# The two 32x32 mixing matrices of each batch: applied one after the other, or multiplied first and applied once

## The edit

The product of the two matrices of each batch is computed first: mat0 is transposed within its 32x32 blocks on VectorE and written as diag0, 12 matmuls of 32 columns multiply it with the split mat1 into a free bank (`zb_ps`), and VectorE builds diag01 from that bank. The split x0 is then multiplied by diag01 alone; x1 and its split no longer exist. `compose` stands on TensorE where the first mix stood, the one mix where the second stood, and the diagonals of the product are built in step 6 on VectorE, the biases in step 5.

```diff
-        diag1 = sb("diag1", [P, 2, GRP, P], f16)
+        mat0t = sb("mat0t", [P, GRP, C])
+        mat1s = sb("mat1s", [P, 2, GRP, C], f16)
+        diag01 = sb("diag01", [P, 2, GRP, P], f16)
         x0s = sb("x0s", [P, 2, GRP, T], f16)
-        x1s = sb("x1s", [P, 2, GRP, T], f16)
...
-            def mix0(b, fill=0):
-
+            def compose(b):
+
+                pe.wait_ge(s_mat1s, 2 * (b + 1))
                 pe.wait_ge(s_diag, 4 * (b + 1))
                 for g in range(GRP):
-                    if g == 2:
-                        keep_warm(fill)
-                    if g % 2 == 0:
-                        pe.wait_ge(x0lo_done, 2 * b + g // 2 + 1)
-                    last = three(pair_ps[g // 2][:, (g % 2) * T:(g % 2 + 1) * T], diag0[:, 0, g, :],
-                                 diag0[:, 1, g, :], x0s[:, 0, g, :], x0s[:, 1, g, :], True, True)
-                    if g % 2:
-                        last.then_inc(pe_x1, 1)
-
-            def mix1(b):
-
-                pe.wait_ge(x1lo_done, 2 * (b + 1))
-                pe.wait_ge(s_diag1, 4 * (b + 1))
+                    last = three(zb_ps[:, g * C:(g + 1) * C], diag0[:, 0, g, :], diag0[:, 1, g, :],
+                                 mat1s[:, 0, g, :], mat1s[:, 1, g, :], True, True)
+                last.then_inc(pe_mat01, 1)
+
+            def mix(b):
+
+                pe.wait_ge(x0lo_done, 2 * (b + 1))
+                pe.wait_ge(s_diag01, 4 * (b + 1))
                 for k in range(KT):
                     cut = slice(k * P, (k + 1) * P)
                     for g in range(GRP):
-                        last = three(pair_ps[k][:, g * P:(g + 1) * P], x1s[:, 0, g, cut], x1s[:, 1, g, cut],
-                                     diag1[:, 0, g, :], diag1[:, 1, g, :], True, True)
+                        last = three(pair_ps[k][:, g * P:(g + 1) * P], x0s[:, 0, g, cut], x0s[:, 1, g, cut],
+                                     diag01[:, 0, g, :], diag01[:, 1, g, :], True, True)
                     last.then_inc(pe_x2, 1)
...
                         out3(j - 1)
                     if m == 5 and not last_block:
                         if first:
-                            pe.wait_ge(s_t3f, 3)
+                            pe.wait_ge(s_t3f, 1)
                         else:
-                            pe.wait_ge(y_done, 2 * j)
-                        mix0(j + 1)
+                            pe.wait_ge(z3f_done, j)
+                        compose(j + 1)
                 if not last_block:
-                    mix1(j + 1)
+                    if first:
+                        pe.wait_ge(s_t3f, 3)
+                    else:
+                        pe.wait_ge(y_done, 2 * j)
+                    mix(j + 1)
                 if first:
                     pe.wait_ge(s_lo_pool, 1)
...
             pe.wait_ge(s_lo, N_A)
             keep_warm(14)
-            mix0(0, 2)
-            keep_warm(5)
-            mix1(0)
+            compose(0)
+            keep_warm(7)
+            mix(0)
             keep_warm(7)
             body(0, True, False)
...
-            def x1_hi(b):
-                for h in range(2):
-                    act.wait_ge(pe_x1, 2 * b + h + 1)
-                    half(x1s[:, 0, 2 * h:2 * h + 2, :].rearrange("p g t -> p (g t)"), pair_ps[h][:], INV
-                         ).then_inc(x1hi_done, 1)
...
-            def diagonal(mat, diag, his, done, b):
+            def diagonal(mat, scale, diag, his, done, b):
 
                 for q in range(BPG):
                     part = slice(q * C, (q + 1) * C)
-                    nc.vector.tensor_copy(diag[part, 0, :, part], mat[part]).then_inc(his, 1)
+                    tsc(diag[part, 0, :, part], mat[part], scale, None, ALU.mult).then_inc(his, 1)
                 for q in range(BPG):
                     part = slice(q * C, (q + 1) * C)
                     dve.wait_ge(his, 4 * b + q + 1)
-                    lo(diag[part, 1, :, part], mat[part], diag[part, 0, :, part]).then_inc(done, 1)
+                    lo(diag[part, 1, :, part], mat[part], diag[part, 0, :, part], scale).then_inc(done, 1)
 
             def diagonals0(b):
 
...
                 nc.vector.scalar_tensor_tensor(mat0[:], got0[:], WS, eye32[:].unsqueeze(1).to_broadcast([P, GRP, C]),
                                                ALU.mult, ALU.add).then_inc(s_mat0, 1)
                 dve.wait_ge(s_mat0, b + 1)
-                diagonal(mat0, diag0, s_hi0, s_diag, b)
+                nc.vector.transpose(mat0t[:].rearrange("p g c -> p (g c)"), mat0[:].rearrange("p g c -> p (g c)")
+                                    ).then_inc(s_mat0t, 1)
+                dve.wait_ge(s_mat0t, b + 1)
+                diagonal(mat0t[:], 1.0, diag0, s_hi0, s_diag, b)
 
             def picked1(b, ad):
 
-                after(dve, s_diag1, 4 * b)
+                after(dve, s_mat1s, 2 * b)
                 for a, mask, dst in zip(ad, (group_p, group_s), (w1_p, w1_s)):
                     nc.vector.tensor_tensor(dst[:], w1_tab[:, bass.ds(a, 1), :].to_broadcast([P, GRP, C]),
                                             mask[:, bass.ds(b, 1), :].rearrange("p i g -> p (i g)").unsqueeze(2)
                                             .to_broadcast([P, GRP, C]), ALU.mult).then_inc(s_w1s, 1)
                 dve.wait_ge(s_w1s, 2 * (b + 1))
                 nc.vector.tensor_tensor(mat1[:], w1_p[:], w1_s[:], ALU.add).then_inc(s_mat1, 1)
-
-            def diagonals1(b):
                 dve.wait_ge(s_mat1, b + 1)
-                diagonal(mat1, diag1, s_hi1, s_diag1, b)
+                nc.vector.tensor_copy(mat1s[:, 0], mat1[:]).then_inc(s_mat1s, 1)
+                dve.wait_ge(s_mat1s, 2 * b + 1)
+                lo(mat1s[:, 1], mat1[:], mat1s[:, 0]).then_inc(s_mat1s, 1)
+
+            def diagonals01(b):
+                dve.wait_ge(pe_mat01, b + 1)
+                diagonal(zb_ps[:, 0:P].rearrange("p (g c) -> p g c", c=C), INV, diag01, s_hi01, s_diag01, b)
 
             def x0_lo(b, halves=range(2)):
                 for h in halves:
                     dve.wait_ge(x0hi_done, 2 * b + h + 1)
                     cut = slice(2 * h, 2 * h + 2)
                     lo(x0s[:, 1, cut, :], x0[:, cut, :], x0s[:, 0, cut, :]).then_inc(x0lo_done, 1)
-
-            def x1_lo(b, halves=range(2)):
-                for h in halves:
-                    dve.wait_ge(x1hi_done, 2 * b + h + 1)
-                    his, los = (x1s[:, n, 2 * h:2 * h + 2, :].rearrange("p g t -> p (g t)") for n in range(2))
-                    lo(los, pair_ps[h][:], his, INV).then_inc(x1lo_done, 1)
...
                     if m == 4 and not last_block:
                         ad = adapters(dve, j + 1)
                         picked1(j + 1, ad)
-                        diagonals1(j + 1)
                     if m == 5 and not last_block:
-                        x1_lo(j + 1)
+                        biases(dve, j + 1, ad)
                     if m == 5 and first:
                         dve.wait_ge(s_lo, N_A + 1)
                         pick(ad0, add, add_blk, s_dblk)
...
                         dve.wait_ge(s_bdhi, j + 1)
                         lo(bd_blk[3 * Q:], bd_got[3 * Q:], bd_blk[3 * Q:], WS).then_inc(s_bdlo, 1)
                     if m == 6 and not last_block:
-                        biases(dve, j + 1, ad)
+                        diagonals01(j + 1)
                     if m == 3 and first:
                         dve.wait_ge(s_t3, 1)
...
             picked1(0, ad)
             dve.wait_ge(s_zero, 3 + NAD)
             diagonals0(0)
-            diagonals1(0)
             x0_lo(0, [0])
+            diagonals01(0)
             x0_lo(0, [1])
             up_lo(0, 2)
-            x1_lo(0, [0])
-            x1_lo(0, [1])
             x2_copy(0)
             x2_lo(0)
```

More of the change, by code:

```diff
@@ L200, in build @@
         s_vals, s_ident = sem("vals_done"), sem("identity_done")
-        s_diag1 = sem("diag1_built")
-        s_mat0, s_mat1, s_hi0, s_hi1 = sem("mat0_done"), sem("mat1_done"), sem("diag0_hi_done"), sem("diag1_hi_done")
+        s_diag01 = sem("diag01_built")
+        s_mat0, s_mat0t, s_mat1, s_mat1s = (sem(n) for n in (
+            "mat0_done", "mat0_transposed", "mat1_done", "mat1_split"))
+        s_hi0, s_hi01 = sem("diag0_hi_done"), sem("diag01_hi_done")
         s_edge, s_x0sp, s_ylast = sem("edge_batches_done"), sem("x0_last_group_loaded"), sem("last_group_stored")
@@ L206, in build @@
         s_ready = sem("gather_may_start")
[L207 to L210, removed]
+        pe_mat01, pe_x2, pe_z, pe_gate, pe_up, pe_zd, pe_d, pe_z3, pe_y = (sem(n) for n in (
+            "pe_mat01", "pe_x2", "pe_z", "pe_gate", "pe_up", "pe_zd", "pe_down", "pe_z3", "pe_y"))
+        x0hi_done, x0lo_done = sem("x0hi_done"), sem("x0lo_done")
         x2f_done, x2hi_done, x2lo_done = sem("x2f_done"), sem("x2hi_done"), sem("x2lo_done")
@@ L301, in _ @@
             nc.gpsimd.memset(diag0[:], 0.0).then_inc(s_zero, 1)
-            nc.gpsimd.memset(diag1[:], 0.0).then_inc(s_zero, 1)
```

(4 more changed lines are left out.)

## The computation

```python
# x (128, 32, 256); w0 = weights0[i0] and w1 = weights1[i1] are (128, 32, 32)
x = x + einsum('bct,bcd->bdt', x, w0)
x = x + einsum('bct,bcd->bdt', x, w1) + bias[i1][:, :, None]
gate, up = lora_linear(x, Wg, Ag, Bg, i1), lora_linear(x, Wu, Au, Bu, i1)   # 256 -> 1024
x = x + lora_linear(silu(gate) * up, Wd, Ad, Bd, i1)                        # 1024 -> 256
x = x + x @ W.T + scale[i3] * (x @ A[i3].T) @ Bm[i3].T
```

## The kernel as it stood

| | before |
|---|---|
| time, median of 3 runs | 442.51 us (440.49 to 443.8) |
| time of the profiled execution | 442.59 us |
| its span in the profile | 440.8 us |
| granted TensorE clock, mean | 0.984 of full speed |
| PE (TensorE matmul) busy | 395.0 us, 90% |
| DVE (VectorE) busy | 300.6 us, 68% |
| ACT (ScalarE) busy | 175.3 us, 40% |
| POOL (GpSimd) busy | 158.9 us, 36% |
| PE share of the chain that ended last | 82% |
| DVE share of that chain | 8% |

### Profiler output for the unedited kernel

The page is one execution under the profiler, slowest core; times in us unless marked ns, Lnnn a source line. Parts: engine busy times, 40 slices in busy tenths (PEclk is TensorE's granted clock), DMA queues, the critical chain, the costliest instruction groups (busy, mean ns, idle before and its releaser), DMA issues.

```text
span 440.8 us, 6298 instructions
## 1 busy us (share of the span) xinstructions
PE 395.0 (90%) x2122; PEld 239.8 (54%) x2122; DVE 300.6 (68%) x643; ACT 175.3 (40%) x295; POOL 158.9 (36%) x175
## 2 busy tenths in 40 slices
PE   0047699799999999999999999999999999999993
PEld 0014366346774576556754676457655675467542
DVE  6777979975688386847696569837784769652521
ACT  0081444335444345435433534434553543352411
POOL 3384944470017600653035501570065204300402
PEclk9996989999999999999999999999999999999998
DMA  7850100220004100411022100410040102100101
GB/s 182 253 156 5 49 2 1 68 71 25 0 2 150 34 24 0 127 32 49 0 81 75 52 0 0 155 42 12 0 139 21 48 0 103 54 0 0 49 0 48
DMA packets 17299, 23.22 MB, mean 53 GB/s; under 512 B 10056, under 2 KB 12360, under 8 KB 17160
## 3 DMA queue, kind: packets, MB, share of 16 engines
q0 software_dynamic: 6688, 18.10, 12.9%
q1 hardware_dynamic: 1816, 3.54, 2.2%
q10 hardware_dynamic: 8784, 1.44, 1.9%
HBM read 18.88 MB, written 4.19 MB: 52 GB/s over the span
## 4 chain that ended last, share of the span: by engine, by line
PE 82%; DVE 8%; ACTq 5%; issue 3%; ACT 1%; POOL 1%; DVEq 0%
PE bank L394 23%; PE bank L396 22%; PE bank L395 22%; PE bank L538 5%; PE bank L492 3%; PE bank L494 3%; ACTq L593 3%; DVE diag L722 1%; PE bank L477 1%; DVE diag L736 1%; PE bank L553 1%; POOL out_x L338 1%; DVE hf L862 1%; ACTq L589 1%; DVE hs L722 1%
## 5 line engine op out<-in xcount | busy, mean ns | idle before, releaser
L394 PE MATMUL bank<-x2s,wgu 128*128 128x512 f16 x256 | 97.6, 381 | 3.5 <-DVE wgu L723 1.7
L395 PE MATMUL bank<-x2s,wgu 128*128 128x512 f16 x256 | 97.0, 379 | 0.0
L396 PE MATMUL bank<-x2s,wgu 128*128 128x512 f16 x256 | 97.0, 379 | 0.0
L663 ACT ACTIVATE silu<-bank 128x512 f32<-128x512 f32 x64 | 38.1, 596 | 110.0 <-PE bank L492 109.6
L862 DVE SCALAR_TENSOR_TENSOR hf<-bank,silu 128x512 f32<-128x512 f32 x64 | 44.1, 689 | 44.1 <-ACT silu L663 33.3
L366 POOL COPY rows_b_blk<-rows_b 128x1 uint32 (+1 forms) x7 | 3.8, 547 | 145.8 <-issue 145.8
L338 POOL DMA_INDIRECT out_x<-y,rows_out x31 | 34.9, 1127 | 58.4 <-ACT y L585 44.9
L394 PEld LDWEIGHTS bank<-x2s,wgu 128*128 128x128 f16 x256 | 36.7, 144 | 24.8 <-ACT silu L663 3.4
L394 PE MATMUL bank<-hs,wdd 128*128 128x512 f16 x128 | 48.6, 380 | 0.6 <-DVE x2f L782 0.6
L395 PE MATMUL bank<-hs,wdd 128*128 128x512 f16 x128 | 48.5, 379 | 0.0
L396 PE MATMUL bank<-hs,wdd 128*128 128x512 f16 x128 | 48.5, 379 | 0.0
(11 more groups left out here) (200 smaller groups left out, 702.9 us busy)
## 6 DMA issues: line engine op xcount, KB each, us to landing
wgu_raw<-in_L_cond_Wg SPq DMA_DIRECT2D x2, 512.0 KB, 7.0
wgu_raw<-in_L_cond_Wu SPq DMA_DIRECT2D x2, 512.0 KB, 11.2
wd_raw<-in_L_cond_Wd SPq DMA_DIRECT2D x1, 1024.0 KB, 13.1
ad_raw<-in_L_cond_Ad ACTq DMA_DIRECT2D x1, 512.0 KB, 17.7
out_x<-y,rows_out POOLq DMA_INDIRECT x31, 2.5
got<-in_L_cond_weights,rows_blk POOLq DMA_INDIRECT x28
x<-in_x,rows_blk POOLq DMA_INDIRECT x28, 2.7
y<-in_L_cond_W ACTq DMA_DIRECT2D x1, 256.0 KB, 5.1
```

What stands on the lines that cost most here:

```text
L394: nc.tensor.matmul(ps, whi, vhi, start=start, stop=False)
L395: nc.tensor.matmul(ps, wlo, vhi, start=False, stop=False)
L396: return nc.tensor.matmul(ps, whi, vlo, start=False, stop=stop)
L663: nc.scalar.activation(silu[:, m % 2], gate_ps[m % 2][:], ACT.Silu, scale=INV).then_inc(silu_done, 1)
```

## Measured

The kernel now needs 3.4% more time.

The changed kernel takes 457.93 us (median of 4 runs, 454.57 to 459.2) against 442.78 us (4 runs, 440.49 to 443.8): 1.034 times the time before, 95% interval 1.027 to 1.041, or 15 us more. The profiled execution took 454.57 us, the quickest of the four, so its trace shows 12 of these 15 us.

What follows compares the result with a forecast made beforehand. TensorE, busy for 90% of the span, was taken as the bound. Two new waits less the matmul saving cost 2.05 us per block, 14.4 us over seven; less 2.0 us before the first block, 442.5 becomes 454.9 us, range 448 to 461.

Steps and rivals of the forecast that it cites:

- The wait ahead of the composition: Per block, TensorE starts composing near 218.7 instead of 217.58, since VectorE must still split mat1: 1.1 us lost.
- The wait ahead of the mix: Per block, the product's diagonals, built in step 6, are ready near 226.5 where TensorE was ready at 224.93: 1.6 us lost.
- The saving of the short matmuls: Per block on TensorE, 12 matmuls of 256 columns (1.31 us) give way to 12 of 32 (0.66 us): 0.65 us saved.
- The sum for a block: Two waits less the matmul saving, 1.1 + 1.6 - 0.65 = 2.05 us lost per block; seven blocks 14.4 us.
- Block 0: No term of its own: the loss of 2.05 us per block was taken times seven blocks.
- The prologue: Before the first block, VectorE loses x1 splits and waits (3.7 us) and gains some 1.7 us of work: 2.0 us saved.
- The total: Whole kernel: 442.5 + 14.4 - 2.0 = 454.9 us; 86% chance of slower by over 1%.
- The way to the other side: VectorE, freed in steps 4 and 5, comes early enough that neither wait arises: 436 us; 6% for faster by over 1%.

## Review

### Why the prediction was right, and where its terms were off

The forecast was 455 us (448 to 461); 457.93 us was measured. (A block of 16 batches goes through steps 0 to 7 of the dense part; the composition for the next block stands behind step 5 on TensorE, the mix behind step 7. A time such as 221.86 is one of a profile's timeline.) The frame of the forecast was that TensorE bounds the kernel, that the change saves it some matmul time, and that two new waits for VectorE cost more than that in each block.

**The main cause.** The kernel is slower because TensorE waits for VectorE twice in every steady block, 1.15 us ahead of the composition and 1.87 us ahead of the mix, since VectorE's program has the split of mat1 behind step 4's hidden-layer work and the product's diagonals behind step 6's. It is not the composing: with mat1 split in step 3 and the diagonals built in step 5, the same arithmetic took 434.21 us, 0.982 times the kernel before. With the first move alone it was 448.33 us, with the second alone 444.46 us.

**The wait ahead of the composition**, forecast as 1.1 us from the time when mat1 was ready before, is shown by the profile as 1.12 to 1.15 us in blocks 2 to 6. The cause was right. The forecast, however, counted from start to start, and so counted the wait costs 1.30 us, which is what a block gained when mat1 was split a step earlier. (The profile's idle time begins at the end of the last matmul, some 0.16 us after the next one could have started.) The 0.2 us between 1.1 and 1.30 are mostly the handover: from the end of the split (221.72) to the first matmul that reads it (221.86) pass 0.14 us, which the sum left out.

**The wait ahead of the mix**, forecast as 1.6 us, shows as 1.87 us, and from start to start it costs 2.02 us, which a block gained when the diagonals were built a step earlier. The chain was right: SiLU of step 6, product and split of the hidden layer, the small split of the down-projection weights, then the diagonals. Two things were missing from the size: the 0.27 us that four casts cost more when they read the bank that TensorE wrote (1.24 us) instead of an SBUF tile (0.97 us, the same instruction on mat0t), and 0.15 us of handover from the last subtraction (ended at 230.14) to the first matmul (230.29). In the kernel with the old arithmetic and the late diagonals, where the cast is from SBUF, the wait was 1.68 us.

**The saving of the short matmuls** was undersized: 0.66 us was taken for twelve matmuls of 32 columns, at the 55 ns of a 128-column matmul. They start 25 ns apart and take 0.31 us (221.86 to 222.17), so the saving was 1.0 us a block, not 0.65. The Trainium skill, page "TensorE: Matmul & The Clock Gate", section "Wait — 56ns, not 53.3ns?", gives about 25 ns as the least distance between two starts; this trace agrees. Worked out from its figure, the twelve would be estimated at 0.3 us.

**The sum for a block** was 2.05 us, and 2.23 us was measured: 1.30 + 2.02 - 1.00 = 2.32 us, less about 0.1 us. The last term lies in the down projection. Its 16 LoRA matmuls take 3.57 us to the next matmul before (226.27 to 229.84), 3.46 us in the changed kernel (231.62 to 235.08) and 3.68 us in the kernel with both moves (220.47 to 224.15). That is also why both moves save 0.87 us a block against the kernel before and not the full 1.0 us. What holds the matmuls up there was not traced. So the block came out near the forecast in part by luck: both waits were priced some 0.2 and 0.4 us too low, and the saving 0.35 us too low.

**Block 0** was counted like the others, and this step of the forecast failed: up to the composition of block 1 it cost 6.25 us more, in place of the 3.2 us that 1.1 + 1.6 + 1.1 - 0.65 make (block 0 with its two waits, and the first wait of block 1). TensorE stood for 6.85 us ahead of the composition, and then ran at half speed for 3.8 us. The trace of the changed kernel, TensorE and VectorE with GpSimd beside it:

```profile
53.23 4.11 POOL L352 TENSOR_TENSOR wdd<-wd_raw,wdd 128x2048 f16<-128x2048 f32 x1
...
53.63 4.26 DVE L715 TENSOR_TENSOR hs<-hf,hs 128x512 f16<-128x512 f32 x1
...
68.87 1.15 POOL L352 TENSOR_TENSOR w3t<-w_f,w3t 128x512 f16<-128x512 f32 x1
68.90 1.27 DVE L715 TENSOR_TENSOR mat1s<-mat,mat1s 128x128 f16<-128x128 f32 x1
...
70.27 0.18 PE L396 MATMUL bank<-mat1s,diag 128*128 128x32 f16 x1 [6.85 <-issue]
...
70.59 0.63 PE L396 MATMUL bank<-x2s,wgu 128*128 128x512 f16 x1
```

VectorE was late by then. A subtraction that elsewhere takes 0.68 us took 4.26 us beside a GpSimd subtraction of 4.11 us, and the split of mat1 itself took 1.27 us in place of 0.29 us beside another. How the lateness divides among such operations was not tested. They are not new either: the kernel before has subtractions of 3.90 and 2.31 us in block 0. What is new is that TensorE needs mat1 right there. The trace before already shows the price of that:

```profile
70.63 0.27 PE L394 MATMUL bank<-x0s,diag 128*128 128x256 f16 x1
...
73.35 0.29 DVE L759 TENSOR_TENSOR mat<-w_p,w_s 128x128 f32<-128x128 f32 x1
```

mat1 was ready at 73.64 us in block 0, and the first mix stood at 70.63 us. With the 0.55 us of the split that is a wait of 3.6 us, an estimate, where the forecast put the 1.1 us of a steady block. The profile calls the wait of 6.85 us "issue", but the composition started 0.1 us behind the end of the split of mat1. The kernel with that split one step earlier waited 1.77 us there, and then 5.45 us ahead of the mix of the same block: in block 0 the lateness of VectorE was paid at the next handover. With the diagonals a step earlier as well, the 1.77 us stayed and the mix did not wait at all.

**The prologue** was to save 2.0 us by the x1 splits that fall away. The changed kernel's profile starts the dense work 6.4 us earlier, but the three other kernels with the composition, whose prologue is the same program, start it at 44.75, 44.74 and 45.78 us, and the two with the old arithmetic at 47.42 and 46.23 us: means of 45.1 and 46.8, some 1.7 us earlier. That fits the 2.0 us, but it does not confirm them: executions of one and the same prologue lie up to 4.8 us apart (41.02 to 45.78). The other four and more microseconds of this trace are the luck of one execution, which was also the quickest of the four. That they are what separates its 454.57 us from the median of 457.93 us is likely, but the other three have no trace.

**The total.** In the trace, five steady blocks added 11.2 us, block 0 with the first wait of block 1 added 6.25 us, what follows the last composition 0.9 us, and the early start gave back 6.4 us: 11.9 us, where the forecast had 14.4 - 2.0 = 12.4 us. That the profiled 454.57 us falls on the forecast sum of 454.9 us is luck, since an early start covered a block 0 priced 3 us too low. The median is 3 us above the forecast, and inside its range.

**The way to the other side**, VectorE early enough that no wait arises (436 us), did not happen in the change as it stands: VectorE was freed of work in steps 4 and 5, and then idled for 1.00 us until the SiLU of step 6, where it had not idled before. It is what the two moves then brought about, at 434.21 us.

### What to carry to other kernels

When work is replaced, look up where its replacement stands in each engine's program, and what stands ahead of it there. The new operand of TensorE is ready when the last thing in front of it is done, and with TensorE as the bound each such wait counted in full here (the 1.15 and 1.87 us that the profile shows cost 1.30 and 2.02 us); the old order had been fitted to other operands. The reading is cheap: put the time at which the operand would be ready in the trace before beside the time at which its reader is ready, and do it for the first block as well as for a steady one (1.1 us against 6.85 us here). If the new work is cheaper and still late, look for idle time on the late engine further ahead (here 2.66 us, behind the split of x0) and for a neighbour that nobody needs yet (the biases), and exchange them before giving up the idea.

### What the runs showed of the hardware

- Twelve 128x128 by 128x32 float16 matmuls, each with its own weights, start 25 ns apart at the full clock (212.75, 212.78, 212.80 us); with 128 columns they start 56 ns apart (24 in 1.34 us), with 256 columns 109 ns (12 in 1.31 us). Loading 128x128 weights for each of them (0.10 us by the trace) does not show in the spacing.
- A VectorE subtraction with both inputs in SBUF, 128x512, took 4.26 us instead of 0.68 us beside a GpSimd subtraction of 128x2048 that took 4.11 us; the kernel with both moves shows the same pair, 4.26 beside 4.11 us. The VectorE product that started at 53.02 us, while the same GpSimd operation began, and reads one of its inputs from a bank of PSUM took its usual 0.68 us. The Trainium skill, page "SBUF — State Buffer", section "SBUF: two separate sides", has the two engines share a pair of ports as an exclusive lock, and a VectorE operation with two SBUF inputs among those that need it. This pair agrees: the subtraction ended 0.55 us behind the GpSimd operation (57.89 against 57.34 us). Not every pair of this trace does: a like subtraction that started at 50.07 us took 1.90 us and ended inside a GpSimd scaling that by the profile ran from 47.72 to 53.15 us.
- The granted clock was 0.88 in the changed kernel's stretch from 41.0 to 82.2 us, against 0.95 in the stretch of the kernel before from its first dense matmul to the same place. Behind the wait of 6.85 us matmuls of 512 columns started 0.43 us apart for 3.8 us, which is the lower level (1.2 GHz), and then again 0.22 us apart; the first dense matmuls of that stretch, behind a wait of 1.66 us, ran at the lower level too. The waits of 1.15 and 1.87 us did not lower it: the granted clock was 1.00 over the steady blocks.
- From the end of a VectorE operation to the start of the TensorE matmul that waited for it passed 0.14 us (221.72 to 221.86) and 0.15 us (230.14 to 230.29; with the old arithmetic 231.87 to 232.02).
- A transpose of the 32x32 blocks of a 128x128 float32 tile took VectorE 0.31 us, about what a subtraction of that size takes (0.29 us).
